# Attention: a second buffer of probabilities, the value matmuls behind the masks of the next step but one, shifts and transposes alternating

### Which function is being tuned?

```python
B, S, E = x.shape            # 64, 64, 256
H = 16
D = E // H                   # 16
q, k, v = (proj(Wq), proj(Wk), proj(Wv))
scores = jnp.einsum('bhsd,bhtd->bhst', q, k) * scale
scores = jnp.where(mask[None, None, :, :], -jnp.inf, scores)
attn = jax.nn.softmax(scores, axis=-1)
out = jnp.einsum('bhst,bhtd->bhsd', attn, v)
out = out.transpose(0, 2, 1, 3).reshape(B, S, E)
out = out @ Wo.T
rms = jnp.sqrt(jnp.mean(out * out, axis=-1, keepdims=True) + EPS)
```

### What does the change do?

`probs` gets a second buffer, used by the parity of the step, and the exponential of step u waits for the transposes of step u - 2 instead of u - 1. On PE the value matmuls of step u - 1, which closed step u, become those of step u - 2 and stand right behind the scores and masks of step u; shifts and transposes, which came in the order turn 0, turn 1, shift 0, turn 2, shift 1, turn 3, shift 2, shift 3, now alternate from shift 0 to turn 3, and the projection closes the step. On ACT exponentials and copies alternate in the same way, behind the copy `heads` of step u - 2. The amount of computation is the same. The diff leaves the index `u % 2` of four more uses of `probs` out here.

```diff
@@ attention
-        probs = s.sb("probs", [P, GROUPS, CH])
+        probs = s.sb("probs", [P, 2, GROUPS, CH])
...
@@ tensor, step(u)
                     if live(u):
                         scores(u)
-                    if live(u - 1):
-                        turn(u - 1, 0)
-                        turn(u - 1, 1)
+                    if live(u - 2):
+                        values(u - 2)
                     if live(u):
                         shift(u, 0)
                     if live(u - 1):
-                        turn(u - 1, 2)
+                        turn(u - 1, 0)
                     if live(u):
                         shift(u, 1)
                     if live(u - 1):
-                        turn(u - 1, 3)
+                        turn(u - 1, 1)
                     if live(u):
                         shift(u, 2)
+                    if live(u - 1):
+                        turn(u - 1, 2)
+                    if live(u):
                         shift(u, 3)
+                    if live(u - 1):
+                        turn(u - 1, 3)
                     if live(u - 2):
                         project(u - 2)
-                    if live(u - 1):
-                        values(u - 1)
...
@@ scalar
                 def exponent(u, g):
                     act.wait_ge(shift_ready, unit(u, g))
-                    need(act, turned, unit(u - 1, g))
-                    nc.scalar.activation(probs[:, g, :], score_bank[g][:, :], ACT.Exp, scale=SCALE).then_inc(exp_ready, 1)
+                    need(act, turned, unit(u - 2, g))
+                    nc.scalar.activation(probs[:, u % 2, g, :], score_bank[g][:, :], ACT.Exp, scale=SCALE).then_inc(exp_ready, 1)
...
@@ scalar, step(u)
                     if live(u - 2):
                         heads(u - 2)
-                    if live(u - 1):
-                        turned_copy(u - 1, 0)
-                        turned_copy(u - 1, 1)
                     if live(u):
                         exponent(u, 0)
                     if live(u - 1):
-                        turned_copy(u - 1, 2)
+                        turned_copy(u - 1, 0)
                     if live(u):
                         exponent(u, 1)
                     if live(u - 1):
-                        turned_copy(u - 1, 3)
+                        turned_copy(u - 1, 1)
                     if live(u):
                         exponent(u, 2)
+                    if live(u - 1):
+                        turned_copy(u - 1, 2)
+                    if live(u):
                         exponent(u, 3)
+                    if live(u - 1):
+                        turned_copy(u - 1, 3)
```

More of the change, by code:

```diff
@@ L1130, in turn @@
                     for x in range(2 * KT):
-                        last = nc.tensor.transpose(turn_bank[g % 2][:, block(x)], probs[:, g, block(x)], w["ident"][:, :])
+                        last = nc.tensor.transpose(turn_bank[g % 2][:, block(x)], probs[:, u % 2, g, block(x)], w["ident"][:, :])
                     last.then_inc(turned, 1)
@@ L1196, in sum_up @@
                     v.wait_ge(exp_ready, unit(u, g))
-                    nc.vector.tensor_reduce(sums[:, g, :], probs[:, g, :].rearrange("p (h n) -> p h n", n=SEQ),
+                    nc.vector.tensor_reduce(sums[:, g, :], probs[:, u % 2, g, :].rearrange("p (h n) -> p h n", n=SEQ),
                                             AX_X, ALU.add).then_inc(sum_ready, 1)
@@ L1238, in normalise @@
                     pool.wait_ge(inv_ready, unit(u, g))
-                    part = probs[:, g, :].rearrange("p (h n) -> p h n", n=SEQ)
+                    part = probs[:, u % 2, g, :].rearrange("p (h n) -> p h n", n=SEQ)
                     nc.gpsimd.tensor_tensor(part, part, bcast_last(inv[:, g, :], SEQ), ALU.mult).then_inc(norm_ready, 1)
```

### What does the profiler show before the change?

One profiled execution on the slowest core, in us unless ns is written; L12 is line 12 of the kernel. 1 busy time (PEld: TensorE's weight loads), 2 busy tenths in 40 slices (PEclk: granted clock), 3 DMA queues, 4 the chain that ended last, 5 costly groups with the idle time before them and its releaser, 6 DMA issues. The chain is left out here.

```text
span 585.7 us, 12602 instructions
## 1 busy us (share of the span) xinstructions
PE 485.0 (83%) x4337; PEld 353.8 (60%) x4342; DVE 425.6 (73%) x1004; ACT 359.5 (61%) x677; POOL 163.8 (28%) x205
## 2 busy tenths in 40 slices
PE   2779856569999999999998679999999652998587
PEld 1667734347878888788886547777777451333233
DVE  4898886746676675766665289888888377599877
ACT  0253984546664646547463167888888781999593
POOL 2000000071100000000000257777776355466300
PEclk9996666869999999999999889999999975899879
DMA  7760000002322323323320000000000000000025
GB/s 195 263 239 1 1 1 1 0 1 91 92 91 75 100 80 91 87 76 91 87 56 1 1 2 3 4 2 4 3 3 3 2 0 0 2 1 0 0 86 202
DMA packets 16546, 29.81 MB, mean 51 GB/s; under 512 B 4696, under 2 KB 4984, under 8 KB 16240
## 3 DMA queue, kind: packets, MB, share of 16 engines
q1 hardware_dynamic: 13312, 25.56, 13.5%
q10 hardware_dynamic: 3056, 3.56, 2.0%
q0 software_dynamic: 128, 0.03, 0.0%
HBM read 24.84 MB, written 4.31 MB: 50 GB/s over the span
## 5 line engine op out<-in xcount | busy, mean ns | idle before, releaser
L894 ACT ACTIVATE moe_high<-moe_act_h 128x512 fp32r<-128x512 f32 x64 | 40.4, 632 | 65.3 <-DVE moe_act_h L968 59.2
L1240 POOL TENSOR_TENSOR att_probs<-att_probs,att_inv 128x512 f32<-128x512 f32 x64 | 67.6, 1087 | 34.1 <-DVE att_inv L1203 34.1
L1021 POOL COPY mask_pad<-gate_high 128x32 f32 (+1 forms) x16 | 6.3, 424 | 222.8 <-POOLq L590 115.6
L951 DVE TENSOR_TENSOR moe_low<-moe_act_h,moe_high 128x512 fp32r<-128x512 f32 x64 | 45.3, 708 | 31.9 <-ACT moe_high L894 31.3
L820 PE MATMUL moe_bank<-moe_high,w_high 128*128 128x512 f32 x128 | 51.7, 404 | 2.8 <-DVE moe_low L951 2.8
L1539 PE MATMUL ffi_bank<-ffi_xq,gu_t 128*128 128x512 bf16 (+1 forms) x188 | 46.7, 393 | 7.0 <-DVE ffi_xq L1556 3.4
L968 DVE TENSOR_TENSOR moe_act_h<-moe_act_h,big 128x512 f32<-128x512 f32 x56 | 38.6, 689 | 17.8 <-ACT moe_act_h L905 17.8
L905 ACT ACTIVATE moe_act_h<-moe_bank,b 128x512 f32<-128x512 f32 x64 | 43.5, 680 | 12.7 <-PE moe_bank L791 12.6
L820 PE MATMUL moe_bank<-moe_high,w_low 128*128 128x512 f32 x128 | 51.2, 400 | 0.0
L820 PE MATMUL moe_bank<-moe_low,w_high 128*128 128x512 f32 x128 | 50.9, 397 | 0.0
L1272 ACT ACTIVATE att_probs_t<-att_bank 128x512 f32<-128x512 f32 x64 | 37.5, 612 | 20.6 <-PE att_bank L1131 20.6
(11 more groups left out here) (238 smaller groups left out, 1220.9 us busy)
## 6 DMA issues: line engine op xcount, KB each, us to landing
big<-gate_dram SPq DMA_DIRECT2D x56, 256.0 KB, 3.1
x_all<-in_x SPq DMA_DIRECT2D x8, 512.0 KB, 6.5
out<-ffo_y SPq DMA_DIRECT2D x8, 512.0 KB, 2.6
big<-in_w ACTq DMA_DIRECT2D x1, 1024.0 KB, 7.5
big<-in_w SPq DMA_DIRECT2D x1, 1024.0 KB, 10.0
big<-in_down ACTq DMA_DIRECT2D x1, 704.0 KB, 6.9
big<-in_gate ACTq DMA_DIRECT2D x1, 640.0 KB, 4.9
big<-in_up ACTq DMA_DIRECT2D x1, 640.0 KB, 6.0
```

The costliest lines, as they stand in the source:

```text
L894: nc.scalar.activation(high[:, n % 2, :], act_h[:, n % 2, :], ACT.Copy).then_inc(high_ready, 1)
L951: nc.vector.tensor_tensor(low[:, n % 2, :], act_h[:, n % 2, :], high[:, n % 2, :].bitcast(F32), ALU.subtract).then_inc(low_ready, 1)
L1240: nc.gpsimd.tensor_tensor(part, part, bcast_last(inv[:, g, :], SEQ), ALU.mult).then_inc(norm_ready, 1)
```

### What were the times without the change?

| what | value |
|---|---|
| measured, median of 3 | 584.93 us |
| the profiled execution, its own time | 587.45 us |
| its span in the trace | 585.7 us |
| attention, first score matmul to last projection matmul begun | 334.9 to 464.1 us |
| PE busy in 375 to 400 us | 24.50 of 25 us |
| DVE busy in 375 to 400 us | 22.49 us |
| ACT busy in 375 to 400 us | 21.14 us |
| POOL busy in 375 to 400 us | 18.28 us |
| granted PE clock in 375 to 400 us | 1.00 |

### Did it help?

The edit cost 1.4% of the run time.

The changed kernel takes 593.93 us (median of 4 runs, 592.42 to 594.72) where the kernel before took 585.62 us beside it: a ratio of 1.0137 with a 95% interval of 1.0103 to 1.0172, or about 8.3 us. The time lies 0.4 us above the range of the prediction (583.5 to 593.5), 5.1 us above its likeliest value. The profiled execution took 594.72 us.

What follows compares the result with a forecast made beforehand. The prediction took PE's work plus PE's stalls to bound each attention step. An extra 0.27 us per step over 15 steady steps adds 4 us, filling and draining little, giving 588.8 us, range 583.5 to 593.5 us.

Steps and rivals of the forecast that it cites:

- The clean step: PE's attention step: two stalls of about 0.3 us replace one, next scores start at 7.8 us, 0.27 us more per step.
- The sum: Over the 15 steady steps of attention, 0.27 us more per step makes 4 us.
- Filling and draining: Outside the 15 steady steps of attention: said to change little, with no size given.
- The rival of the prediction: In attention, ACT keeps PE free of stalls: 7.25 us per step, about 581 us; faster by over 0.5% got 0.14.

### Why the prediction had the direction right and the size wrong

The four groups of a step are numbered 0 to 3; exponential, copy, shift and transposes g are those of group g. Copies go through two PSUM banks in turn, so transposes 2 wait for copy 0 and transposes 3 for copy 1. A clean step is one without the pauses told of below. The prediction was 4 us more than before (588.8 us); it became about 8.3 us (593.93 us).

- **The clean step: right.** The prediction said that the change takes no work off PE, that the second buffer frees nothing, and that two stalls of about 0.3 us before the third and fourth group of transposes replace one, for a step of 7.8 us instead of 7.53. The measured step is 7.85 us; transposes 2 and 3 start 0.14 us after copies 0 and 1 end. It is an effect of ACT's order: the value matmuls stand behind the masks, the copy of the heads waits for them and goes ahead, and an exponential stands between copy 0 and copy 1. With only that exponential moved behind copy 1 the step was 7.52 us again and the kernel took 589.88 us instead of 593.93. This is the main cause of the measured loss: 14 x 0.32 = 4.5 us of about 8.3 us. The place of the heads alone couldn't be shown to cost anything: with the heads moved behind both copies, transposes 2 came only 0.05 us earlier and the kernel took 594.33 us.
- **The sum: the step that failed.** It put at nothing what steps take beyond a clean one. "Two stalls of about 0.3 us replace one: 0.27 us more per step. Over 15 steady steps that is 4 us" took every step to be a clean one. Six of them are longer, because PE pauses for 0.37 to 0.90 us in or right behind the value matmuls, at instructions that are 256 apart or a multiple of it. Against the kernel before, steps that weren't clean took 2.6 us more, over 14 steps. The size of these pauses goes with the time at which the last exponential of a step ends. The scores wait for it, and the transfer of the next block of instructions began only between 0.05 and 1.11 us after the start of the scores, for the six. PE runs through scores, masks and values in about 2.7 us, and the new block was entered no sooner than 2.4 us after its transfer began. With only the value matmuls moved behind the masks the exponential ended 0.11 us before the next scores and the kernel took 594.93 us; with nothing changed in that kernel but the exponentials moved ahead on ACT it ended 0.75 us before and the kernel took 590.49 us. In the kernel before, the values come first in the run of small matmuls and the scores, with their wait for the exponential, behind them; where a block boundary fell into the scores, its transfer had begun at least 2.0 us before them, and the longest delay there was 0.2 us.
- **Rule and trace.** The Trainium skill, "Runtime: NRT & Kernel Launch", section "Instruction fetch mechanics", says that each engine's instruction memory is a FIFO "refilled in 16 KiB blocks (256 instructions)". The spacing of the pauses, and the 0.02 MB that the one transfer moved, agree. It also calls the cost of crossing a block boundary "mostly hidden"; here it was not where a boundary fell among small matmuls, 8 ns per instruction, and reached 1.94 us in one run.
- **What stays open: what starts a transfer.** In the six kernels with the values behind the masks, the transfers ahead of the places of the pauses all began 1.0 to 2.1 us after the exponential that the scores wait for had ended, which fits a transfer held back by that wait. It was not isolated from other effects of the order on ACT, and it isn't the whole rule: in the kernel before, the values wait in the same way for the last copy, and the transfers ahead of boundaries in the scores had begun by 0.1 us after that copy ended, most of them earlier or at its end.
- **Filling and draining.** The prediction said that they "change little"; from the last scores to the next stage it was 0.7 us more.
- **The rival of the prediction**, ACT keeping ahead so that PE has no stall and a step takes 7.25 us, came in no run; the best clean step was 7.52 us.
- **The two halves of the change need each other.** The alternation with the values left at the end of the step took 597.74 us, as PE idles 0.6 us for the row maxima; the values moved with the old order took 594.93 us. Putting copy 1 ahead of exponential 1 and exponential 3 ahead of copy 2 (587.57 us) repairs most of the loss, but it stays 0.4% above the kernel before.

### What carries over to other kernels?

When two engines feed each other through a ring of two buffers, write down their orders side by side: an instruction put between two copies delays every matmul block that waits for the second one, even where both engines have idle time. A long run of very small matmuls can also use up instructions faster than they come, as the 272 of scores, masks and values did here; what shortened these pauses was to release the wait in front of the run earlier. If a group stalls with "issue" in only some steps of an unrolled loop, count the instructions between the stalls.

### What did the hardware show unexpectedly?

In the six kernels with the value matmuls behind the masks, PE paused at boundaries of 256 instructions that fell among these matmuls or right behind them: at the same six places in each, though two of those in the best one were too short to matter (0.05 and 0.01 us). It never paused so inside values that stood behind the projection. The block was entered 2.2 to 2.7 us after its transfer began in all 36 cases, though the transfer itself is of one 16 KB packet that took 0.9 to 1.4 us. And the order on ACT, another engine, changed the time of the kernel from 594.93 to 590.49 us, mostly through the length of these pauses (together 8.5 and 4.4 us), with PE's order untouched.
